# A transformer block on one core: the last three steps of the tokens' FP4 chain move from GpSimd to VectorE

### What does this kernel compute?

```python
x = L0_attn_x                       # (2, 2048, 256)
xn = _layernorm(x, axis=-1)
x = x + attention(xn, ...) + ffn(xn, w_gate, w_up, w_down)

def fp4_quant_dequant(x):           # blocks of 16 along the last axis
    xb = x.reshape(shape[:-1] + (shape[-1] // BLOCK, BLOCK))
    scale = jnp.maximum(jnp.max(jnp.abs(xb), axis=-1, keepdims=True) / 6.0, 1e-12)
    xn = xb / scale
    idx = jnp.searchsorted(_MID, jnp.abs(xn))
    return (_GRID[idx] * jnp.sign(xn) * scale).reshape(shape)

def ffn(x, w_gate, w_up, w_down):   # 256 -> 704 -> 256, each input and weight rounded
    gate, y = fp4_linear(x, w_gate), fp4_linear(x, w_up)
    return fp4_linear(silu(gate) * y, w_down)
```

### Which lines change?

VectorE's `x_chain` runs steps 9, 10 and 11 (sum, difference, product with the scale) after its steps 2 to 8. GpSimd's `x_chain` goes, at the start (tiles 0 and 1) and in each tile. The last three steps still count in `x_late`.

```diff
@@ GpSimd
-            def x_chain(s, i, step):
-                if step == X_LAST + 1:
-                    pool.wait_ge(x_step, (s + 1) * X_DVE)
-                else:
-                    pool.wait_ge(x_late, s * X_POOL + step - 1 - X_LAST)
-                if step == 9:
-                    ins = nc.gpsimd.tensor_tensor(xw[i], xw[i], xr[i], ALU.add)
-                elif step == 10:
-                    ins = nc.gpsimd.tensor_tensor(xw[i], xr[i], xw[i], ALU.subtract)
-                else:
-                    if not isinstance(s, int) or s >= 2:
-                        pool.wait_ge(xq_turned, s - 1)
-                    ins = nc.gpsimd.tensor_tensor(blocks(xq[i]), blocks(xw[i]), spread(x_small[i][:, 2, :]), ALU.mult)
-                ins.then_inc(x_late, 1)
-            for step in range(X_LAST + 1, CHAIN + 1):
-                x_chain(0, 0, step)
             for piece in ("gate_end", "up_end"):
                 for step in ON_POOL:
                     quantise_weight(nc.gpsimd, piece, step)
-            for step in range(X_LAST + 1, CHAIN + 1):
-                x_chain(1, 1, step)
...
-            def tile_step(s, i):
-                low_of_qk(s, i)
-                for step in range(X_LAST + 1, CHAIN + 1):
-                    x_chain(s + 2, i, step)
...
             for s in range(TILES):
-                if s < TILES - 2:
-                    tile_step(s, s % 2)
-                else:
-                    low_of_qk(s, s % 2)
+                low_of_qk(s, s % 2)
@@ VectorE, x_chain
                 if step == X_FIRST:
                     dve.wait_ge(xn_ready, s + 1)
+                elif step <= X_LAST + 1:
+                    dve.wait_ge(x_step, s * X_DVE + step - X_FIRST)
                 else:
-                    dve.wait_ge(x_step, s * X_DVE + step - X_FIRST)
+                    dve.wait_ge(x_late, s * X_POOL + step - 1 - X_LAST)
...
-                ins.then_inc(x_step, 1)
+                elif step == 9:
+                    ins = V.tensor_tensor(xw[i], xw[i], xr[i], ALU.add)
+                elif step == 10:
+                    ins = V.tensor_tensor(xw[i], xr[i], xw[i], ALU.subtract)
+                elif step == 11:
+                    if s >= 2:
+                        dve.wait_ge(xq_turned, s - 1)
+                    ins = V.tensor_tensor(blocks(xq[i]), blocks(xw[i]), spread(neg), ALU.mult)
+                ins.then_inc(x_step if step <= X_LAST else x_late, 1)
@@ VectorE, tile_step (per step, after h_chain(s, step))
-                    if after[1] and X_FIRST <= step <= X_LAST:
+                    if after[1] and X_FIRST <= step:
                         x_chain(s + 2, i, step)
@@ VectorE, start
-            for step in range(X_FIRST, X_LAST + 1):
+            for step in range(X_FIRST, CHAIN + 1):
                 x_chain(0, 0, step)
...
-            for step in range(X_FIRST, X_LAST + 1):
+            for step in range(X_FIRST, CHAIN + 1):
                 x_chain(1, 1, step)
```

### Where does the old version spend its time?

How to read it: one execution, slowest core, us unless ns; L and a number is a source line. 1 busy time by engine, 2 the same in 40 slices (tenths; PEclk the granted TensorE clock), 3 DMA queues, 4 the chain that set the end, 5 groups by cost and what they waited for, 6 DMA issues and landing times.

```text
span 1311.1 us, 26471 instructions
## 1 busy us (share of the span) xinstructions
PE 1259.0 (96%) x7524; PEld 619.0 (47%) x7524; DVE 1094.5 (83%) x2677; ACT 808.2 (62%) x1761; POOL 304.6 (23%) x440
## 2 busy tenths in 40 slices
PE   6799999999999999999999999999999999999998
PEld 4577777777776333333333333333333333333237
DVE  7979998888897899888888788888878889889403
ACT  2454455444453677776776676777767677677782
POOL 4634434344432110111101111021010111111112
PEclk9999999999999999999999999999999999999999
DMA  7022221311111250160080052034008008000003
GB/s 228 13 48 55 61 50 37 61 37 29 33 37 38 37 66 2 19 83 2 2 101 3 3 73 30 2 45 57 3 4 100 3 2 98 5 2 2 1 1 128
DMA packets 74489, 52.40 MB, mean 40 GB/s; under 512 B 54399, under 2 KB 68503, under 8 KB 74351
## 3 DMA queue, kind: packets, MB, share of 16 engines
q1 hardware_dynamic: 74350, 50.69, 22.8%
HBM read 33.51 MB, written 16.78 MB: 38 GB/s over the span
## 4 chain that ended last, share of the span: by engine, by line
PE 85%; DVE 8%; issue 2%; ACT 2%; POOL 1%; DMA 0%; SPq 0%; DVEq 0%; POOLq 0%; ACTq 0%
PE bank L905 20%; PE bank L854 19%; PE bank L883 17%; PE bank L731 10%; PE bank L763 6%; PE bank L724 4%; PE bank L978 2%; PE bank L716 2%; PE bank L757 1%; PE bank L871 1%; PE bank L786 1%; DVE bank L1304 1%; ACT arena L1125 1%; PE bank L862 1%; DVE chunk_max L1299 1%
## 5 line engine op out<-in xcount | busy, mean ns | idle before, releaser
L1299 DVE TENSOR_REDUCE chunk_max<-bank 128x1 f32<-128x512 f32 x768 | 500.8, 684 | 57.2 <-PE bank L854 55.6
L1125 ACT ACTIVATE arena<-bank 128x512 f32<-128x512 f32 (+1 forms) x640 | 318.0, 581 | 139.4 <-PE bank L883 139.3
L854 PE MATMUL bank<-arena 99*128 99x512 bf16 (+3 forms) x1204 | 344.7, 353 | 1.6 <-DVE chunk_max L1299 0.4
L883 PE MATMUL bank<-arena 102*128 102x512 bf16 (+3 forms) x1280 | 336.9, 349 | 6.8 <-issue 5.8
L1304 DVE CUSTOM_DVE_ANT_0 bank<-bank,mask_row 128x128 f32<-128x128 f32 (+3 forms) x512 | 248.5, 496 | 37.8 <-PE bank L854 37.3
L854 PEld LDWEIGHTS bank<-arena 99*128 99x128 bf16 x1204 | 96.7, 97 | 322.8 <-DVE chunk_max L1299 160.8
L883 PEld LDWEIGHTS bank<-arena 102*128 102x128 bf16 x1280 | 119.4, 98 | 109.4 <-ACT arena L1125 13.7
L1125 ACT ACTIVATE w_rest<-bank 128x512 f32<-128x512 f32 (+1 forms) x320 | 127.2, 473 | 63.8 <-PE bank L883 63.1
L905 PE MATMUL bank<-arena 128*32 128x512 f32 (+1 forms) x1280 | 164.4, 586 | 1.0 <-ACT o_t L1135 0.6
L731 PE MATMUL bank<-w_gate_up,arena 128*128 128x512 f32 (+1 forms) x512 | 162.0, 460 | 0.0
L1125 ACT ACTIVATE w_gate_up<-bank 128x512 f32<-128x512 f32 (+1 forms) x320 | 139.6, 536 | 34.7 <-PE bank L883 34.2
(11 more groups left out here) (127 smaller groups left out, 1382.6 us busy)
## 6 DMA issues: line engine op xcount, KB each, us to landing
arena<-qk_scratch SPq DMA_DIRECT2D x84, 256.0 KB
qk_scratch<-arena SPq DMA_DIRECT2D x96, 128.0 KB, 2.2
out_dram<-x_all SPq DMA_DIRECT2D x8, 512.0 KB, 2.9
arena<-qk_scratch SPq DMA_DIRECT2D x48, 64.0 KB, 3.1
x_all<-in_L_attn_x_dram SPq DMA_DIRECT2D x1, 2304.0 KB, 14.3
x_all<-in_L_attn_x_dram SPq DMA_DIRECT2D x1, 1536.0 KB, 10.2
arena<-neg_rows SPq DMA_DIRECT2D x96, 4.0 KB
arena<-alibi_dram SPq DMA_DIRECT2D x8, 96.0 KB
```

The lines of the kernel that those rows point to most:

```text
L854: nc.tensor.matmul(ring_ps[slot][:, 0:keys], q_t[i][0:ROWS_MAX, h, t * P:(t + 1) * P], k_t[i][0:ROWS_MAX, h, c * GROUP:c * GROUP + keys], ...
L883: last = nc.tensor.matmul(score_ps[h][:, off:GROUP], k_t[i][0:ROWS_EXP, h, kb * P:(kb + 1) * P], q_t[i][0:ROWS_EXP, h, g * GROUP + off:(g ...
L1125: nc.scalar.activation(probs[step % PROB_BUFFERS][:, h, off:GROUP], score_ps[h][:, off:GROUP], ACT.Exp).then_inc(exped, 1)
L1299: V.tensor_reduce(dst, scores[:, 0:keys], AX.X, ALU.max).then_inc(taken, 1)
```

### What were the times without the change?

| | |
|---|---|
| time, median of 3 runs | 1313.08 us (1312.25 to 1313.72) |
| profiled execution | 1312.84 us, span 1311.1 us |
| busy: TensorE matmul (PE) | 1259.0 us, 96% |
| VectorE (DVE) | 1094.5 us, 83% |
| ScalarE (ACT) | 808.2 us, 62% |
| GpSimd (POOL) | 304.6 us, 23% |
| 200 to 300 us: PE, DVE, POOL busy | 100.00, 89.99, 42.85 us |

### What did the forecast say?

The prediction took TensorE to set the pace in the tile stage, some 11.6 us a tile. Its terms, 3 + 1.25 + 1 - 1, gave about +4 us: 1317.2 us, range 1313.0 to 1322.5.

### Faster or slower?

The edit cost 0.91% of the run time.

| | before | after |
|---|---|---|
| time, median | 1312.66 us (1311.93 to 1313.72) | 1325.91 us (1323.09 to 1326.90) |
| ratio | 1 | 1.0091, 95% interval 1.0077 to 1.0105 |
| profiled execution, span | 1312.84, 1311.1 us | 1323.09, 1321.4 us |
| busy: PE, DVE, POOL | 1259.0, 1094.5, 304.6 us | 1260.1, 1120.8, 201.2 us |

The change costs 0.9%, 13 us; the time lies above the predicted range. The traces show 10.3 us of it, because the profiled execution of the changed kernel was its fastest.

The account below looks back on a forecast made before the run.

Parts of the forecast that it names:

- slower, because VectorE takes on more than it gets back: Whole kernel: work added to VectorE exceeds what returns, about +4 us, 1317.2 us; chance of slower 0.65.
- the start costs 1.25 us for the second chain and 1 us for the third: Ahead of the tiles: VectorE is itself on the second token chain; the third takes about 4.4 us instead of 3.4.
- freeing GpSimd gives up to 1 us back: At the start: the first token chain frees GpSimd for its weights earlier, worth up to 1 us.
- a tile has room as far as VectorE waits ahead of the hidden chain's first product: Tile stage: VectorE waits for TensorE once a tile, about 0.95 us, and the change spends that room.
- late tiles cost nothing: Later tiles: the net 0.95 us just fits VectorE's wait of 0.95, so most cost nothing.
- the tiles with layer-norm sums: Five or six tiles where VectorE's wait is down to 0.17 us: about 0.5 us lost each, 2.5 to 3 together.
- three steps add 1.25 us a tile: VectorE in each tile: three added operations of 256 columns, like one of 418 ns, 1.25 us in all.
- 0.31 us comes back as GpSimd leaves VectorE alone: VectorE in each tile: an operation stretched beside GpSimd falls from 1205 ns towards 892, returning about 0.3 us.

### Why was the prediction wrong: GpSimd's next work at the start, and a result that came too late in tiles with room?

The main cause: the three steps on VectorE made TensorE wait in three places, and two of them were forecast as small (1.25 us) or as nothing. At the start the freed GpSimd began its next work earlier and held VectorE up: with only tiles 0 to 2 moved the kernel took 4.5 us longer. In the traces another 3.3 us are lost up to tile 12, where VectorE has no time left, and 2.0 us behind, where it has time but empties a shared bank too late.

- **Forecast: slower, because VectorE takes on more than it gets back.** Right in direction, a third of the size: about 4 us were forecast, 13.3 measured.
- **Forecast: the start costs 1.25 us for the second chain and 1 us for the third, and freeing GpSimd gives up to 1 us back.** This is the first step that failed: 1.25 us in sum, 4.5 measured. Freed of the chain, GpSimd did its next job, the last step on the down weights, 4.9 us earlier, beside VectorE's work on tile 0. VectorE's product of 256 columns took 2.80 us instead of 0.41 beside GpSimd's 3.23 us, and step 10 of the hidden chain for 1.84 instead of 0.88 us beside GpSimd's following operation. TensorE waited 8.14 us for the tokens instead of 4.15. Holding that GpSimd step back until the chain was through took 6.1 us off the changed kernel in time and 3.5 us in the trace; what was left, the longer chains on VectorE, cost 0.5 to 1.2 us, about the forecast sum. The earlier work of a freed engine was counted as a gain and was the larger loss. TensorE's half clock behind the wait is not part of it: with the start as before it came back at half clock in three of four traces.
- **Forecast: a tile has room as far as VectorE waits ahead of the hidden chain's first product (0.95 us a tile), so late tiles cost nothing.** This is the second step that failed. VectorE's wait shrank from 19.1 to 7.7 us in 20 tiles and did not run out behind tile 12, yet with only tiles 13 to 31 moved the kernel took 3.7 us longer (2.0 us by the trace). The wait that mattered was TensorE's. Its early row maxima share one bank, and each waits until VectorE has read the last one; VectorE reads the second at the end of its tile, behind the added steps. In six late tiles the third early matmul came about 0.3 us later, in one of them 2.65 instead of 2.37 us behind the start of `up`. With that maximum read ahead of the chains' last step, and all of VectorE's work unchanged, TensorE lost nothing more from tile 12 on. The same move took 7.7 us off the changed kernel and nothing measurable off the time of the kernel before.
- **Forecast: the tiles with layer-norm sums, where VectorE's wait is too short for the added work, lose 2.5 to 3 us together.** This held, in size and reason: 3.3 us between tiles 4 and 12, 1.4 us of it in the first of them and 0.3 to 0.5 us in each of the next four. VectorE, which waited 1.5 us in four such tiles of the kernel before, had no wait left in 56 us. With the maximum read earlier in both kernels the change still costs 3.0 us there, by the traces.
- **Forecast: three steps add 1.25 us a tile, and 0.31 us comes back as GpSimd leaves VectorE alone, net 0.95.** Both terms were too large, and the errors nearly cancel, which is luck. The steps take some 1.0 us, as each overlaps the next instruction. 0.17 us came back: step 11 fell from 1205 to 881 ns and step 9 from 1039 to 883, but step 10 rose from 1012 to 1320, since GpSimd's remaining operation of 1.42 us moved beside it.

What stretches VectorE there is a wait for GpSimd's operation. GpSimd's 3.23 us on the weights ran from 58.81 to 62.04 us; VectorE's product, begun at 59.52, ended at 62.32, and with the GpSimd operation started later the same product took 0.41 us. The Trainium skill says so too ("SBUF — State Buffer", section "SBUF: two separate sides"): a VectorE operation with two inputs in SBUF and a GpSimd operation that reads SBUF contend for a shared pair of ports, and whichever starts second waits until the other is through. The trace agrees: VectorE's product ends 0.28 us behind GpSimd's operation.

What stays open: some 3 us of the 13.3, which the profiled execution of the changed kernel does not show. They can be scatter: the interval of the ratio, 1.0077 to 1.0105, is 10.1 to 13.8 us, and the stretch from tile 30's projection to the end, where almost none of the moved work lies, took 912.0 to 919.3 us in the traces of the eight kernels. The two cures together take off 13.8 us by the medians but only 8.2 us by the traces (3.5 at the start and 4.7 by tile 30), and they were not run as one kernel.

### What carries over to other kernels?

An engine's idle time is room only for work that comes behind everything others wait for: look up who waits for each of its results, above all for shared buffers with one place, and count from that result's slack. When work leaves an engine, ask what that engine will start earlier, and beside what. If a move like this is wanted, reorder the few short results that others wait for ahead of the added work; here that took away all of the loss behind tile 12. Up to tile 12, where VectorE has no idle time left, the same order left 3.0 of the 3.3 us that the added work costs.

### What did the runs show of the hardware?

- One GpSimd operation of 3.23 us held up a VectorE operation of 0.41 us by 2.4 us. Which VectorE operation is held up went with where GpSimd's stands: after the change steps 9 and 11 of the hidden chain ran at 883 and 881 ns and step 10 alone took 1320.
- TensorE's clock had fallen to half by the end of an idle stretch of 8.14 us (0.52 over its last 4.30 us), and the work behind ran at 0.50 until about 74 us. Behind an idle stretch of 4.15 us it started at 1.00 and was at 0.50 from 65.0 to 68.4 us, with TensorE busy throughout; in three other executions, behind idle stretches of 4.44 to 4.69 us, the work started at 0.50.
